# The order of the small products, dummies and loads ahead of a spectral attention

**Trace summary.** How to read it: one execution, slowest core, us unless ns; L and a number is a source line. 1 busy time by engine, 2 the same in 40 slices (tenths; PEclk the granted TensorE clock), 3 DMA queues, 4 the chain that set the end, 5 groups by cost and what they waited for, 6 DMA issues and landing times.

```text
span 268.9 us, 4818 instructions
## 1 busy us (share of the span) xinstructions
PE 208.3 (77%) x1454; PEld 189.0 (70%) x1454; DVE 156.2 (58%) x408; ACT 93.3 (35%) x230; POOL 128.8 (48%) x199
## 2 busy tenths in 40 slices
PE   8999998999996019769699787989797889698000
PEld 5998867998995017668699686889696778597000
DVE  4883869798956896443344463546465444444145
ACT  0473541111502959132232433333323232333033
POOL 0000543257730002738468586868688586865300
PEclk9977979999955556999689999979999999979755
DMA  7999300000004450101111112111121112122096
GB/s 209 297 331 326 92 2 0 0 2 0 2 15 157 125 189 10 51 20 49 29 39 39 39 33 45 49 29 40 40 48 44 39 51 39 39 39 40 20 284 184
DMA packets 17919, 20.74 MB, mean 77 GB/s; under 512 B 2737, under 2 KB 13521, under 8 KB 17873
## 3 DMA queue, kind: packets, MB, share of 16 engines
q1 hardware_dynamic: 13520, 14.06, 17.4%
q0 software_dynamic: 3008, 5.87, 9.4%
q10 hardware_dynamic: 1376, 0.64, 1.0%
HBM read 15.61 MB, written 4.95 MB: 76 GB/s over the span
## 4 chain that ended last, share of the span: by engine, by line
PE 42%; issue 17%; DVE 14%; POOL 12%; DMA 5%; another core or an unknown queue 4%; DVEq 2%; ACT 2%; POOLq 1%; SPq 1%
POOL y_rows L901 6%; PE bank L1135 5%; POOL spec L883 5%; PE bank L937 4%; PE bank L989 4%; PE bank L990 4%; PE bank L1125 3%; PE bank L952 3%; DMA y_rows<-spec,lists_now 2%; PE bank L974 2%; PE bank L1123 2%; PE bank L1124 2%; PE bank L1009 2%; PE bank L1032 2%
## 5 line engine op out<-in xcount | busy, mean ns | idle before, releaser
L468 ACT ACTIVATE prod<-bank,b_col 128x256 f32<-128x256 f32 x84 | 38.1, 474 | 92.2 <-PE bank L1125 76.1
L1135 PE MATMUL bank<-w_sb,prod 128*128 128x128 f32 x336 | 48.8, 289 | 17.6 <-DVE prod L790 12.0
L1135 PEld LDWEIGHTS bank<-w_sb,prod 128*128 128x128 f32 x336 | 41.7, 194 | 23.9 <-DVE prod L790 16.7
L790 DVE SCALAR_TENSOR_TENSOR prod<-bank,b_col,prod 128x256 f32<-128x256 f32 x84 | 38.0, 481 | 34.1 <-issue 22.4
L1123 PE MATMUL bank<-xT_hi,w_hi 128*128 128x256 f32 x168 | 51.6, 307 | 0.8 <-DVE xT_lo L760 0.8
L1124 PE MATMUL bank<-xT_lo,w_hi 128*128 128x256 f32 x168 | 49.4, 294 | 0.0
L1125 PE MATMUL bank<-xT_hi,w_lo 128*128 128x256 f32 x168 | 49.3, 294 | 0.0
L901 POOL DMA_INDIRECT y_rows<-spec,lists_now x42 | 43.3, 1032 | 10.0 <-issue 8.3
L883 POOL DMA_INDIRECT spec<-xn_rows,lists_now x40 | 40.1, 1003 | 9.2 <-issue 8.6
L1123 PEld LDWEIGHTS bank<-xT_hi,w_hi 128*128 128x128 f32 x168 | 34.2, 203 | 1.6 <-issue 1.4
L1124 PEld LDWEIGHTS bank<-xT_lo,w_hi 128*128 128x128 f32 x168 | 34.3, 204 | 0.0
(11 more groups left out here) (175 smaller groups left out, 348.9 us busy)
## 6 DMA issues: line engine op xcount, KB each, us to landing
xq<-in_L_ffn_w SPq DMA_DIRECT2D x2, 1024.0 KB, 4.9
xq<-y_rows SPq DMA_DIRECT2D x8, 256.0 KB, 4.7
xq<-in_x SPq DMA_DIRECT2D x2, 512.0 KB, 6.3
x_sb<-in_L_ffn_w SPq DMA_DIRECT2D x1, 1024.0 KB, 12.3
w_spare<-in_L_ffn_w SPq DMA_DIRECT2D x1, 1024.0 KB, 13.1
xn_rows<-xq SPq DMA_DIRECT2D x4, 256.0 KB, 2.3
out<-ctx_sb SPq DMA_DIRECT2D x4, 256.0 KB, 2.5
const<-const_table SPq DMA_DIRECT2D x1, 675.0 KB, 10.6
```

Of the source, the lines that this page charges most:

```text
L468: nc.scalar.activation(silu[:, c, :], bank[:, c, XT:2 * XT], ACT.Silu, bias=b1_col[:, e * 2 * FC + FC + c:e * 2 * FC + FC + c + 1]).then_i ...
L790: stt(act[:, c, :], bank[:, c, 0:XT], b1_col[:, e * 2 * FC + c:e * 2 * FC + c + 1], silu[:, c, :], ALU.add, ALU.mult).then_inc(act_ready, 1)
L1135: last = mm(bank[:, 5 + h, 0:D], act[:, c, h * P:(h + 1) * P], w2_sb[:, e * FC + c, :], start=(c == 0), stop=(c == FC - 1))
```

**Starting point.**

| what | value |
|---|---|
| median of 3 runs | 272.42 us (267.51 to 272.96) |
| the profiled execution | 270.66 us, its span 268.9 us, mean granted clock 0.868 |
| TensorE busy | 208.3 us (77%) |
| VectorE busy | 156.2 us (58%) |
| GpSimd busy | 128.8 us (48%) |
| ScalarE busy | 93.3 us (35%) |
| chain that ended last | TensorE 42%, issue 17%, VectorE 14%, GpSimd 12%, DMA 5% |

**Task.**

```python
q = layernorm(x) * (1.0 + STRENGTH * (s[..., None] - 0.5)) * (1.0 + 0.1 * wave)   # s: logistic map of the norm
Q = q @ Wq.T + bq;  K = mem @ Wk.T + bk;  V = mem @ Wv.T + bv
Qf, Kf, Vf = (jnp.fft.fft(A, axis=-2) for A in (Q, K, V))
QK = hamilton(Qf * filt, Kf * filt)
QKV = hamilton(QK, Vf * filt)
x = x + jnp.fft.ifft(QKV, axis=-2).real
# then, on layernorm(x): gate, top 2 of 8 experts, silu(gh) * xh, second product, weighted sum, added to x
```

**Modification.** The w1 load of the first two experts is issued only when the second half of x has landed. Ahead of context's products, 17 dummies become 4; of its 16 Nyquist products 12 are followed by two dummies each, and the last four come behind the first transform. q's Nyquist products 8 to 11 come in front of the third transform, 12 to 15 stay behind it. The projections of q and k signal by themselves, ahead of v's.

```diff
@@ sync queue
             sp.dma_start(ctx_sb[:], ctx_t).then_inc(ctx_in_s, 16)
+            sp.wait_ge(x_in[1], 16)
             sp.dma_start(w1_pair[0], w1[0:2].rearrange("e d h -> d e h")).then_inc(w1_in[0], 16)
@@ scalar, keep_q
-                a.wait_ge(proj_done, g + 1)
+                a.wait_ge(qk_done, g + 1)
@@ vector, stage
                     v.wait_ge(half2_ready, g)
+                v.wait_ge(v_done, g + 1)
                 multiply(mat[:].rearrange("p i q d -> p (i q) d"), bank[:, 4 + par, 0:256], prod2).then_inc(prod2_ready, 1)
@@ tensor
-            keep_warm(17)
+            keep_warm(4)
             pe.wait_ge(ctx_in_s, 16)
-            nyquist(1, ctx_sb, range(NT))
+            for t in range(0, NT - 4):
+                nyquist(1, ctx_sb, [t])
+                keep_warm(2)
@@ tensor, project
                     last = mm(dst, src[:, 1], basis[:, i, 1, :], start=False, stop=True, skip_group_check=True)
-                last.then_inc(proj_done, 1)
+                    if i == 1:
+                        last.then_inc(qk_done, 1)
+                last.then_inc(v_done, 1)
@@ tensor
             dft(0)
+            nyquist(1, ctx_sb, range(NT - 4, NT))
             nyquist(0, q_sb, range(0, 4))
@@ tensor
             project(1)
+            nyquist(0, q_sb, range(8, 12))
             dft(2)
-            nyquist(0, q_sb, range(8, NT)).then_inc(nyq_dft, 1)
+            nyquist(0, q_sb, range(12, NT)).then_inc(nyq_dft, 1)
```

More of the change, by code:

```diff
@@ L283, in build @@
         q_basis_ready, last_sums = sem("q_basis_ready"), sem("last_sums")
-        dft_done, spec_ready, proj_done, prod1_ready, half1_ready, prod2_ready, half2_ready, sums_ready, att_done, x1_ready = (
-            sem(n) for n in ("dft_done", "spec_ready", "proj_done", "prod1_ready", "half1_ready", "prod2_ready",
+        dft_done, spec_ready, qk_done, v_done, prod1_ready, half1_ready, prod2_ready, half2_ready, sums_ready, att_done, x1_ready = (
+            sem(n) for n in ("dft_done", "spec_ready", "qk_done", "v_done", "prod1_ready", "half1_ready", "prod2_ready",
                              "half2_ready", "sums_ready", "att_done", "x1_ready"))
```

**Effect.** Run time went down by 2.9%.

The changed kernel took 265.91 us in the median (259.43 to 269.82, 10 runs), against 269.31 us (267.51 to 272.96, 10 runs) for the kernel before, measured beside it. The ratio is 0.9712, 95% interval [0.9634, 0.9791]: faster. The ratios in this document compare only the executions near each kernel's fastest (here two of ten with six of ten, and for the early signal alone six of twelve with two of 29), which is why they can differ from the ratio of the medians (here 0.987).

A forecast was written before the change was run, and what follows sets the result against it. It took TensorE's serial order to bound the stretch to 71 us, through VectorE before the first inverse. Terms 3.3 + 1.8 + 0.9 = 6.0 us, less 0.8 us, gave 267.2 us, range 263.5 to 271.5.

The forecast's parts named there:

- context's dummies as the main term (3.3 us): Behind context's products, 17.5 to about 24 us: dummies hold the clock, so about half of 6.8 us comes back, 3.3 us.
- its second stretch: Low clock from 34 to 37.4 us, behind q's last 16 products and the wait for spec_n, taken as 3.6 us.
- The dummies, which the prediction said add little: Around context's products: 13 fewer dummies ahead, 24 more between, each 0.11 us, claimed to add little.
- q's products 8 to 11 (1.8 us, as an "if"): Behind the third transform: half of 3.6 us, 1.8 us, comes back if the shorter run holds the clock too.
- the early signal (0.9 us): Signalling q, k early lets VectorE begin about 1 us sooner, 0.9 us at the full clock.
- The 0.8 us taken off: VectorE's work on w1, ending at 21.4 us, and later multiplications limit the second projection's move up: 0.8 us deducted.
- Its way to slower: w1 lands at 20.7 us, VectorE and b1_col 3 us late, both low stretches stay: about 274 us; chance of slower 0.05.
- "Nothing behind 45 us changes its own length": After the first inverse at about 45 us, no later work was claimed to get longer or shorter.

**Why the prediction was right on the way and wrong on the size.**

**The direction and the time.** It forecast 267.2 us, 5.2 below a median of 272.42; measured were 265.9 us, and for the kernel before 269.3 over ten runs. The time lies in the range of 263.5 to 271.5, but the three runs of before that it started from lay 3 us too high: set against 269.3 us the forecast is a gain of 0.8%. The measured ratio is 0.9712 [0.9634, 0.9791], 2.9%; by the medians it is 1.3%, by the means 1.5%. A second series of the same kernel gave 267.25 against 269.59 us, 1.1% by the means. That the time came close is in part luck: the sum promised 5.2 us, the medians gave 3.4, and a start 3 us too high hid the difference.

**The main cause.** The changed kernel spends less time at the low level of TensorE's clock, and one stage is 0.98 us shorter. Over 12 executions its low time was 60.1 us, against 69.1 us for the kernel before over 70 of later series; with 0.34 us of time for a us of low clock (the slope between executions of one kernel) that is 3.0 us, and with the 0.98 us of the early signal 4.0 us, the measured difference of the means (266.1 against 270.1 us). In the second series, both kernels on one chip, it is 6.3 (interval 0.1 to 12.5) x 0.34 + 0.98 = 3.1 us, measured 2.9. The same sum gives +1.1 us for the early signal alone, which measured +1.0. Of the parts, the order of q's products 8 to 11 lowered the low time most, by 8.8 and 8.9 us alone.

**The step that failed: context's dummies as the main term (3.3 us).** The prediction read one low stretch, 17.5 to 24 us, took it that dummies between context's products would hold the clock, and priced that at half the stretch. (Half of 6.8 us is 3.4, and its second stretch was 3.4 us long and not 3.6, half 1.7; the two slips cancel.) The clock did not hold each time. Four of six profiled kernels with this order had no low stretch there; the changed kernel's own first profile had one of 13.7 us, and the one with 17 dummies ahead had one of 3.4 us. All five with context's products in one run, this one before included, had 6.8 to 10.2 us. Where it held, the term was too large as well. The second projection, in the kernel before and in the changed kernel's second series:

```profile
26.88 0.63 PE L989 MATMUL bank<-basis,spec 128*128 128x256 f32 x2
```

```profile
24.44 0.63 PE L993 MATMUL bank<-basis,spec 128*128 128x256 f32 x2
```

It began at 24.4 to 24.7 us in the four profiles that held the clock, and at 26.3 to 26.9 us in the three with context's products in one run and 6.8 us of low clock: 2.0 us between the means, not 3.3. The dummies, which the prediction said add little, take the rest: at the full clock a tile of context with its two dummies took 0.36 us and one in the single run 0.22 us, which over 12 tiles is 1.7 us (an estimate), and of that the start of context's products at 12.2 to 12.4 us instead of 12.7 to 13.1 gives back less than 1 us. Over whole executions context's part alone moved the mean by only 0.4 us (interval 3.7 down to 2.9 up), and a fit over all kernels, with each part's share taken to add, puts it at 1.2 us (standard error 0.6).

**The term that was too small: q's products 8 to 11 (1.8 us, as an "if").** Moved alone, they lowered the mean by 3.2 us in two series (intervals 0.8 to 5.5 and 1.4 to 5.0) and the low time by 8.8 and 8.9 us, and the fit puts them at 3.3 us (standard error 0.6); with everything but this part the kernel took 272.29 us beside 271.46, over six executions. In the stage that the prediction looked at, its size was right: from the second projection to the first inverse the kernel before took 18.56 us with 3.4 us of low clock in it, and one that differs only in this order 16.89 us with none, 1.67 us less. But this stretch behind the Nyquist projection was low in two of four profiled kernels with the products in one run and in one of seven with them moved, so that by these profiles it doesn't make the whole 3.2 us. In the gate products the clock was low in three of four, costing 3 to 4 us (11.4 to 12.3 us instead of 8.2 or 8.3), and in one of seven. Why that should follow from an order 40 us earlier isn't shown; eleven profiles are few, and it may be chance. What is measured is the mean and the low time. The ratio of the second series makes no clear difference (0.9947 [0.9891, 1.0003]), and the shares of the three parts are less certain than their sum.

**Right in size, not found in the time: the early signal (0.9 us).** From the second projection to the first inverse every kernel with it and the full clock took 15.91 us, those without 16.89. Yet with the signal alone the kernel took 271.33 us against 269.59, the mean 1.0 us up (interval 0.8 down to 2.8 up), with 6.2 us more of low clock, and the fit gives a loss of 1.0 us (standard error 0.6). Why, no run shows; a sum of critical-path terms had no place for it.

**The 0.8 us taken off was not needed.** It stood for VectorE's work on w1, which was to limit how far the second projection could move up. In the changed kernel VectorE had finished with w1 and b1_col at 23.7 us and then waited 5.31 us for q_basis; that wait is mostly the low clock's, but in the second series, where the clock held, it still waited 0.89 us. The w1 load never came late either: it landed at 15.2 us, as before at 15.3. Before, its issue had been held in the queue for 5.20 us, to 8.22 us, so that the new wait, over at 8.34 us, replaced one delay by another. This was readable before: the profile had the 5.20 us, and the prediction took 3.02 us for the start of the transfer. Its way to slower rested on that.

**"Nothing behind 45 us changes its own length" holds for the code and not for the execution.** The work from the first gate product to the last took 8.2 to 12.4 us, and the loop over experts 137.1 to 141.9 us, from the start of its first product to that of its last, in kernels in which both are the same. An execution's time depends on that as much as on the change.

**What was left out: the spread.** The range was built on three times and one trace. Low time went from 39 to 72 us between executions of the changed kernel, and its time from 259.4 to 270.5. The Trainium skill, page "TensorE: Matmul & The Clock Gate", section "What's actually happening", says that the chip's observation of TensorE runs freely and isn't reset at a kernel's start, so that the point of transition varies, by 500 ns either way. The traces agree that it varies, and by more: in two kernels with context's products in one run, which started at 12.5 and 13.1 us, the clock fell at 14.8 us, within the run, and at 17.1 us, just behind it.

**What to carry to other kernels.**

Where a profile shows TensorE's clock falling behind short or narrow matmuls, it shows one draw: compare the low time, 2 x (1 - clock) x span, over ten or more executions, and only then price a low stretch. Half of a low stretch is its price in a stage that TensorE bounds (1.67 us for 3.4 here); over whole executions take the slope in that kernel (here 0.34 us for a us). Take off what the added dummies cost at the full clock, and try splitting long runs of two-column products by real work first: here that gave more (3.2 us alone) than the dummies (0.4). Before delaying a DMA, read how long its issue was held in the queue: here a wait of the same length moved nothing.

**What the runs showed of the hardware.**

- A TensorE that the profile counts as fully busy can still fall to 1.2 GHz: with 32 matmuls of two columns in one run (3.5 us at the full clock) a low stretch of 6.8 to 10.2 us began within the run or just behind it, at 14.8 to 17.1 us, in five profiles of five; with 256-column dummies between most of them there was one in two of six.
- A us of low clock cost 0.34 us of this kernel's time over whole executions, and 0.49 us in the stage from the second projection to the first inverse (18.56 against 16.89 us, for 3.4 us of low clock). The Trainium skill, page "TensorE: Matmul & The Clock Gate", section "Terms", puts the penalty at the throttled time times the share of pulses lost, which is 0.5 here. The stage agrees; over whole executions the measurement is lower, and in much of this kernel's low time TensorE has nothing to do (0.53 us busy of 10 from 90 to 100 us, at the clock of 0.50, in the kernel before).
- The w1 load's issue took 5.20 us when it came right behind the loads of x and context on the same queue, ending at 8.22 us, and 0.39 us when it waited for x, until 8.34 us; the data landed at the same time (15.3 and 15.2 us).
